# A sandwich of four layers: another order of the steps of the four engines

### What does this kernel compute?

```python
x = x + _layernorm(_L0_attn_ref(_layernorm(x), ...))   # state-space block, N = 64
x = x + _layernorm(_L0_ffn_ref(_layernorm(x), ...))    # dense 256x256 plus a rank-32 term
x = x + _layernorm(_L1_attn_ref(_layernorm(x), ...))   # one-head softmax attention
x = x + _layernorm(_L1_ffn_ref(_layernorm(x), ...))    # ternary weights, hidden 1024, relu squared

# state-space block
dA = jnp.exp(A * Delta)
dB = (dA - 1.0) / (A + EPS) * B_t
Ct = jnp.concatenate([ones, jnp.cumprod(dA, axis=1)[:, :-1, :]], axis=1)
z = dB / (Ct + EPS)
s = jnp.cumsum(z, axis=1)
Y = jnp.einsum('bln,dn->bld', Ct * (Ct * s), Wo) + bo

# last block
h = _bitlinear(x, w_fc) + gate * (x @ v.T @ fast_b.T @ u.T)
r = jnp.maximum(h, 0.0)
return _bitlinear(r * r, w_proj)
```

### What was edited?

Only the eight lists are changed; the functions that run the steps are the same. Each list keeps its steps and holds them in another order. Since PSUM banks follow the PE list, the order in which banks are used moves with it. The diff:

```diff
--- before.py
+++ after.py
@@ -34,66 +34,67 @@
 
 
 PE_FIRST = steps("""
-    ssm_T.0 wo_T.0 rank_T.0 l0_xT.0 lin.0 l0_xT.1 qk_v.0 l0_xT.2 o_T.0 l0_proj.0 u_T.0 l0_xT.3 v_T.0 u_fast.0
-    l0_proj.1 fc_T.0 fc_T.1 pr_T.0 pr_T.1 pr_scales.0 u_sum.0 l0_out.0 l0_out.1 l0_out.2 l0_out.3 f0_xT.0
-    f0_xT.1 f0_out.0 f0_out.1 f0_xT.2 f0_xT.3 f0_out.2 f0_out.3 a_xT.0 a_xT.1 a_xT.2 a_xT.3 G.0 G.1 V.0 V.1
+    ssm_T.0 l0_xT.0 l0_xT.1 wo_T.0 rank_T.0 l0_xT.2 lin.0 l0_xT.3 qk_v.0 l0_proj.0 o_T.0 l0_proj.1 u_T.0 v_T.0
+    u_fast.0 fc_T.0 l0_out.0 l0_out.1 fc_T.1 l0_out.2 pr_T.0 pr_T.1 pr_scales.0 l0_out.3 u_sum.0 f0_xT.0 f0_xT.1
+    f0_out.0 f0_out.1 f0_xT.2 f0_out.2 f0_xT.3 f0_out.3 a_xT.0 a_xT.1 a_xT.2 a_xT.3 G.0 G.1 V.0 V.1
 """)
 PE_STEPS = steps("""
-    scores.0 scores.1 l0_xT.0 scores.2 l0_xT.1 l0_xT.2 l0_proj.0 pv.0 l0_xT.3 l0_proj.1 scores.3 pv.1 scores.4
-    scores.5 wo.0 pv.2 pv.3 scores.6 scores.7 pv.4 wo.1 l0_out.0 l0_out.1 pv.5 l0_out.2 wo.2 pv.6 f1_xT.0 pv.7
-    f1_xT.1 wo.3 low.0 f1_xT.2 l0_out.3 fc.0 fc.1 f0_xT.0 f1_xT.3 fc.2 low.1 fc.3 f0_xT.1 f0_out.0 fc.4 f0_out.1
-    fc.5 fc.6 f0_xT.2 f0_xT.3 fc.7 f0_out.2 f0_out.3 a_xT.0 proj.0 a_xT.1 proj.1 proj.2 a_xT.2 a_xT.3 proj.3 G.0
+    scores.0 scores.1 l0_xT.0 scores.2 l0_xT.1 pv.0 l0_xT.2 l0_xT.3 l0_proj.0 l0_proj.1 scores.3 pv.1 scores.4
+    scores.5 wo.0 pv.2 scores.6 pv.3 pv.4 scores.7 wo.1 pv.5 l0_out.0 wo.2 pv.6 l0_out.1 f1_xT.0 pv.7 l0_out.2
+    f1_xT.1 wo.3 low.0 f1_xT.2 l0_out.3 fc.0 fc.1 f1_xT.3 fc.2 f0_xT.0 f0_xT.1 low.1 f0_out.0 fc.3 f0_out.1 fc.4
+    fc.5 fc.6 f0_xT.2 f0_out.2 f0_xT.3 fc.7 proj.0 f0_out.3 a_xT.0 a_xT.1 proj.1 proj.2 a_xT.2 proj.3 a_xT.3 G.0
     G.1 V.0 V.1
 """)
 ACT_FIRST = steps("""
-    softplus_A.0 ssm_T.0 w_hi.0 wo_T.0 rank_T.0 fc_sums.0 lin.0 l0_xT.0 l0_xT.1 qk_v.0 o_T.0 l0_xT.2 l0_proj.0
-    u_T.0 l0_xT.3 pr_sums.0 l0_proj.1 abs.0 exp.0 ln.0 v_T.0 ct.0 dA.0 u_fast.0 fc_T.0 w_hi.1 fc_T.1 pr_T.0
-    pr_T.1 l0_out.0 pr_scales.0 u_sum.0 l0_out.1 w_hi.2 l0_out.2 l0_out.3 l0_norm_y.0 l0_norm_y.1 l0_norm_y.2
-    f0_xT.0 l0_norm_y.3 f0_xT.1 f0_out.0 f0_out.1 f0_xT.2 f0_xT.3 f0_out.2 f0_norm_y.0 w_hi.3 f0_out.3
-    f0_norm_y.1 f0_norm_y.2 a_xT.0 f0_norm_y.3 w_hi.4 a_xT.1 a_xT.2 a_xT.3 G.0 G.1 V.0 V.1
+    softplus_A.0 l0_xT.0 ssm_T.0 w_hi.0 wo_T.0 rank_T.0 l0_xT.1 l0_xT.2 fc_sums.0 lin.0 qk_v.0 l0_xT.3 o_T.0
+    l0_proj.0 u_T.0 l0_proj.1 pr_sums.0 v_T.0 abs.0 exp.0 u_fast.0 ln.0 fc_T.0 w_hi.1 ct.0 dA.0 l0_out.0
+    l0_out.1 l0_out.2 fc_T.1 pr_T.0 l0_norm_y.0 l0_norm_y.1 l0_norm_y.2 pr_T.1 pr_scales.0 l0_out.3 f0_xT.0
+    l0_norm_y.3 u_sum.0 f0_xT.1 f0_out.0 w_hi.2 f0_xT.2 f0_out.1 f0_norm_y.0 f0_out.2 f0_xT.3 f0_norm_y.1
+    f0_out.3 f0_norm_y.2 a_xT.0 w_hi.3 f0_norm_y.3 a_xT.1 a_xT.2 w_hi.4 a_xT.3 G.0 G.1 V.0 V.1
 """)
 ACT_STEPS = steps("""
-    scores.0 p_hi.0 l0_xT.0 scores.1 l0_xT.1 l0_xT.2 p_hi.1 scores.2 l0_proj.0 l0_xT.3 l0_proj.1 pv.0 abs.0
-    p_hi.2 exp.0 ln.0 pv.1 scores.3 p_hi.3 ct.0 scores.4 dA.0 wo.0 p_hi.4 pv.2 scores.5 p_hi.5 a_norm_y.0 pv.3
-    scores.6 pv.4 p_hi.6 wo.1 l0_out.0 l0_out.1 scores.7 pv.5 p_hi.7 a_norm_y.1 wo.2 pv.6 a_norm_y.2 l0_out.2
-    f1_xT.0 pv.7 l0_norm_y.0 f1_xT.1 wo.3 l0_norm_y.1 low.0 a_norm_y.3 l0_out.3 f1_xT.2 l0_norm_y.2 fc.0 sq.0
-    sq_hi.0 f0_xT.0 f1_xT.3 fc.1 l0_norm_y.3 fc.2 low.1 sq.2 sq_hi.1 f0_xT.1 f0_out.0 fc.3 sq_hi.2 fc.4 f0_out.1
-    sq_hi.3 sq.4 f0_norm_y.0 fc.5 f0_norm_y.1 sq_hi.4 f0_xT.2 fc.6 f0_xT.3 sq.6 fc.7 f0_out.2 sq_hi.5 sq_hi.6
-    a_xT.0 f0_out.3 f0_norm_y.2 sq_hi.7 f0_norm_y.3 a_xT.1 a_xT.2 a_xT.3 f1_norm_y.0 f1_norm_y.1 G.0 G.1
-    f1_norm_y.2 f1_norm_y.3 V.0 V.1
+    scores.0 p_hi.0 l0_xT.0 scores.1 p_hi.1 l0_xT.1 scores.2 l0_xT.2 pv.0 l0_xT.3 p_hi.2 l0_proj.0 l0_proj.1
+    abs.0 exp.0 ln.0 pv.1 scores.3 p_hi.3 ct.0 dA.0 scores.4 scores.5 wo.0 p_hi.4 pv.2 p_hi.5 scores.6 p_hi.6
+    pv.3 pv.4 a_norm_y.0 scores.7 wo.1 pv.5 l0_out.0 p_hi.7 wo.2 a_norm_y.1 pv.6 a_norm_y.2 f1_xT.0 l0_out.1
+    pv.7 l0_norm_y.0 f1_xT.1 l0_norm_y.1 wo.3 l0_out.2 low.0 a_norm_y.3 l0_out.3 f1_xT.2 fc.0 l0_norm_y.2 sq.0
+    fc.1 f1_xT.3 l0_norm_y.3 f0_xT.0 f0_xT.1 sq_hi.0 fc.2 low.1 sq_hi.1 sq.2 fc.3 f0_out.0 sq_hi.2 f0_out.1 fc.4
+    sq_hi.3 f0_norm_y.0 fc.5 f0_xT.2 f0_norm_y.1 sq.4 f0_xT.3 f0_out.2 sq_hi.4 fc.6 sq_hi.5 fc.7 sq.6
+    f0_norm_y.2 f0_out.3 a_xT.0 sq_hi.6 a_xT.1 sq_hi.7 f0_norm_y.3 a_xT.2 f1_norm_y.0 a_xT.3 G.0 G.1 f1_norm_y.1
+    f1_norm_y.2 V.0 V.1 f1_norm_y.3
 """)
 DVE_FIRST = steps("""
-    l0_stat.0 l0_norm.0 ssm_norm.0 l0_stat.1 take.0 A_coef.0 l0_norm.1 l0_stat.2 w_lo.0 o_perm.0 v_norm.0
-    l0_stat.3 l0_norm.2 fc_scale.0 l0_xT.0 l0_norm.3 l0_xT.1 u_gate.0 l0_xT.2 biggest.0 l0_xT.3 fc_sign.0
-    pr_scale.0 delta.0 scales.0 cum.0 num.0 pr_sign.0 rden.0 z.0 s.0 w.0 xs.0 u_parts.0 l0_ystat.0 l0_ystat.1
-    h_bound.0 l0_ystat.2 v_parts.0 f0_stat.0 w_lo.1 l0_ystat.3 f0_stat.1 f0_norm.0 f0_xT.0 f0_norm.1 f0_stat.2
-    f0_stat.3 f0_norm.2 f0_xT.1 f0_norm.3 f0_ystat.0 f0_xT.2 f0_ystat.1 f0_xT.3 f0_ystat.2 f0_ystat.3 a_stat.0
-    a_stat.1 a_norm.0 h_scale.0 w_lo.2 a_xT.0 a_stat.2 a_stat.3 a_norm.1 w_lo.3 a_norm.2 a_norm.3 w_lo.4 a_xT.1
-    a_xT.2 a_xT.3 G.0 G.1 V.0 V.1
+    l0_stat.0 l0_stat.1 l0_stat.2 l0_norm.0 ssm_norm.0 take.0 l0_norm.1 A_coef.0 l0_norm.2 l0_xT.0 w_lo.0
+    l0_stat.3 l0_xT.1 l0_norm.3 o_perm.0 l0_xT.2 v_norm.0 fc_scale.0 u_gate.0 l0_xT.3 biggest.0 fc_sign.0
+    delta.0 pr_scale.0 cum.0 scales.0 rden.0 num.0 z.0 s.0 w.0 xs.0 pr_sign.0 u_parts.0 l0_ystat.0 l0_ystat.1
+    l0_ystat.2 f0_stat.0 l0_ystat.3 f0_stat.1 f0_norm.0 f0_stat.2 f0_xT.0 f0_norm.1 h_bound.0 v_parts.0 w_lo.1
+    f0_norm.2 f0_stat.3 f0_xT.1 f0_ystat.0 f0_xT.2 f0_ystat.1 f0_norm.3 f0_xT.3 a_stat.0 f0_ystat.2 a_norm.0
+    a_stat.1 f0_ystat.3 a_norm.1 h_scale.0 a_stat.2 a_xT.0 a_stat.3 w_lo.2 a_norm.2 a_xT.1 a_norm.3 w_lo.3
+    w_lo.4 a_xT.2 a_xT.3 G.0 G.1 V.0 V.1
 """)
 DVE_STEPS = steps("""
-    l0_stat.0 l0_stat.1 scores.0 l0_norm.0 scores.1 rinv.0 l0_norm.1 l0_stat.2 p_lo.0 l0_norm.2 l0_xT.0 l0_xT.1
-    scores.2 l0_stat.3 l0_xT.2 l0_norm.3 p_lo.1 rinv.1 l0_xT.3 pv.0 p_lo.2 rinv.2 scores.3 delta.0 cum.0 pv.1
-    scores.4 p_lo.3 rinv.3 scores.5 rden.0 a_ystat.0 num.0 z.0 rinv.4 pv.2 p_lo.4 s.0 rinv.5 pv.3 w.0 scores.6
-    xs.0 p_lo.5 rinv.6 scores.7 pv.4 p_lo.6 a_ystat.1 l0_ystat.0 f1_stat.0 pv.5 l0_ystat.1 p_lo.7 a_ystat.2
-    f1_norm.0 rinv.7 pv.6 f1_stat.1 f1_xT.0 f1_stat.2 f1_norm.1 pv.7 f1_norm.2 f1_xT.1 a_ystat.3 l0_ystat.2
-    low.0 f0_stat.0 l0_ystat.3 f1_stat.3 f0_norm.0 f1_norm.3 f0_stat.1 f0_xT.0 f1_xT.2 f1_xT.3 f0_norm.1 sq_lo.0
-    low.1 f0_stat.2 sq_lo.1 f0_xT.1 f0_ystat.0 f0_stat.3 sq_lo.2 f0_ystat.1 f0_norm.2 sq_lo.3 f0_norm.3 a_stat.0
-    f0_xT.2 sq_lo.4 f0_xT.3 a_norm.0 f0_ystat.2 a_stat.1 sq_lo.5 a_xT.0 f0_ystat.3 a_norm.1 proj.0 sq_lo.6
-    sq_lo.7 f1_ystat.0 a_stat.2 proj.1 a_stat.3 a_norm.2 a_xT.1 a_norm.3 f1_ystat.1 proj.2 a_xT.2 a_xT.3
-    f1_ystat.2 proj.3 f1_ystat.3 G.0 G.1 V.0 V.1
+    l0_stat.0 scores.0 l0_norm.0 l0_stat.1 scores.1 l0_norm.1 p_lo.0 l0_stat.2 l0_stat.3 scores.2 l0_norm.2
+    l0_xT.0 l0_xT.1 l0_norm.3 rinv.0 l0_xT.2 l0_xT.3 rinv.1 p_lo.1 p_lo.2 rinv.2 pv.0 scores.3 delta.0 cum.0
+    pv.1 scores.4 p_lo.3 scores.5 rden.0 num.0 rinv.3 pv.2 p_lo.4 rinv.4 z.0 a_ystat.0 scores.6 p_lo.5 s.0 w.0
+    rinv.5 pv.3 p_lo.6 pv.4 scores.7 xs.0 f1_stat.0 a_ystat.1 pv.5 l0_ystat.0 p_lo.7 rinv.6 a_ystat.2 f1_norm.0
+    rinv.7 pv.6 f1_stat.1 f1_xT.0 l0_ystat.1 f1_norm.1 pv.7 f1_stat.2 f1_xT.1 f0_stat.0 a_ystat.3 f1_norm.2
+    low.0 l0_ystat.2 f0_stat.1 f1_stat.3 f1_xT.2 f1_norm.3 l0_ystat.3 f0_norm.0 f0_norm.1 f1_xT.3 f0_xT.0
+    f0_stat.2 sq_lo.0 f0_xT.1 low.1 sq_lo.1 f0_stat.3 f0_ystat.0 sq_lo.2 f0_norm.2 f0_ystat.1 sq_lo.3 f0_norm.3
+    f0_xT.2 a_stat.0 a_stat.1 f0_xT.3 f0_ystat.2 a_norm.0 sq_lo.4 sq_lo.5 a_norm.1 f0_ystat.3 a_xT.0 proj.0
+    sq_lo.6 sq_lo.7 a_stat.2 proj.1 a_stat.3 a_norm.2 a_xT.1 f1_ystat.0 a_norm.3 f1_ystat.1 proj.2 a_xT.2
+    f1_ystat.2 a_xT.3 G.0 G.1 proj.3 f1_ystat.3 V.0 V.1
 """)
 POOL_FIRST = steps("""
-    l0_stat.0 l0_stat.1 l0_stat.2 l0_stat.3 fc_below.0 all_big.0 pr_below.0 den.0 l0_ystat.0 l0_ystat.1 l0_add.0
-    l0_add.1 l0_ystat.2 f0_stat.0 l0_add.2 l0_ystat.3 f0_stat.1 l0_add.3 f0_stat.2 f0_stat.3 all_h.0 f0_ystat.0
-    f0_ystat.1 f0_add.0 f0_add.1 a_stat.0 f0_ystat.2 f0_ystat.3 f0_add.2 f0_add.3 a_stat.1 a_stat.2 a_stat.3
+    l0_stat.0 l0_stat.1 l0_stat.2 l0_stat.3 fc_below.0 all_big.0 den.0 pr_below.0 l0_ystat.0 l0_ystat.1
+    l0_ystat.2 l0_add.0 l0_add.1 f0_stat.0 l0_add.2 l0_ystat.3 f0_stat.1 f0_stat.2 l0_add.3 all_h.0 f0_stat.3
+    f0_ystat.0 f0_add.0 f0_ystat.1 a_stat.0 f0_add.1 f0_ystat.2 a_stat.1 f0_ystat.3 f0_add.2 f0_add.3 a_stat.2
+    a_stat.3
 """)
 POOL_STEPS = steps("""
-    l0_stat.0 l0_stat.1 l0_stat.2 l0_stat.3 den.0 a_ystat.0 a_add.0 a_ystat.1 f1_stat.0 l0_ystat.0 a_ystat.2
-    a_add.1 a_add.2 f1_stat.1 f1_stat.2 l0_ystat.1 l0_add.0 a_ystat.3 l0_ystat.2 a_add.3 f0_stat.0 l0_add.1
```

(8 more changed lines are left out.)

### What did one profiled run look like?

The page is one execution under the profiler, slowest core; times in us unless marked ns, Lnnn a source line. Parts: engine busy times, 40 slices in busy tenths (PEclk is TensorE's granted clock), DMA queues, the critical chain, the costliest instruction groups (busy, mean ns, idle before and its releaser), DMA issues.

```text
span 638.4 us, 9869 instructions
## 1 busy us (share of the span) xinstructions
PE 502.8 (79%) x3216; PEld 337.3 (53%) x3216; DVE 467.9 (73%) x1222; ACT 378.8 (59%) x611; POOL 297.4 (47%) x490
## 2 busy tenths in 40 slices
PE   4916352878988889879978889789979799997894
PEld 2616231544775466446754476356844565675353
DVE  5749646386988987658978795759889786657563
ACT  3756424258667883458567755376678746464772
POOL 2531718020357896211386885203478981015336
PEclk9967585799999999989999999999999999999898
DMA  7200001015440002136410011244400002643001
GB/s 229 74 1 0 1 2 66 0 34 67 84 82 2 2 2 99 38 66 84 83 34 0 1 64 52 55 61 88 83 2 1 1 13 68 107 85 60 2 1 66
DMA packets 76314, 29.63 MB, mean 46 GB/s; under 512 B 70482, under 2 KB 72932, under 8 KB 76260
## 3 DMA queue, kind: packets, MB, share of 16 engines
q1 hardware_dynamic: 76260, 28.93, 20.9%
HBM read 7.95 MB, written 4.19 MB: 19 GB/s over the span
## 4 chain that ended last, share of the span: by engine, by line
PE 31%; DVE 24%; ACT 16%; POOL 14%; issue 12%; SPq 1%; DMA 1%; POOLq 0%; ACTq 0%; DVEq 0%
PE ps_S L601 14%; PE ps_T L601 5%; DVE nmax L1276 3%; PE ps_F L601 3%; DVE xn_f L1179 2%; ACT pr L949 2%; ACT xn_f L848 2%; PE ps_T L707 2%; PE ps_F L609 2%; DVE st_f L1167 2%; DVE r L1301 2%; POOL xf L1375 1%; DVE st_ay L1167 1%; DVE xT_f L1193 1%; POOL ve_f L1361 1%
## 5 line engine op out<-in xcount | busy, mean ns | idle before, releaser
L601 PE MATMUL ps_S<-xT_a,gT 128*128 128x512 f16 x384 | 86.7, 379 | 7.6 <-ACT pr L913 4.0
L601 PE MATMUL ps_S<-xT_b,t_fc 128*128 128x512 f16 x256 | 68.8, 392 | 11.1 <-DVE tT L1272 11.0
L609 PE MATMUL ps_F<-ident,xn_f 128*128 128x128 f32 x192 | 34.3, 307 | 53.3 <-DVE xn_f L1179 44.1
L707 PE MATMUL ps_T<-vv,pT 128*128 128x256 f16 x512 | 62.3, 276 | 4.3 <-DVE on L1287 2.6
L601 PEld LDWEIGHTS ps_S<-xT_a,gT 128*128 128x128 f16 x384 | 36.6, 98 | 52.1 <-ACT pr L913 6.8
L913 ACT ACTIVATE pr<-ps_S,nmax,c_qk 128x1024 f32<-128x1024 f32 x32 | 38.4, 1200 | 34.5 <-DVE nmax L1279 34.5
L601 PE MATMUL ps_T<-t_pr,r 128*128 128x256 f16 x512 | 57.9, 273 | 1.1 <-DVE r L1301 1.1
L609 PEld LDWEIGHTS ps_F<-ident,xn_f 128*128 128x128 f32 x192 | 24.4, 156 | 64.8 <-issue 43.4
L707 PEld LDWEIGHTS ps_T<-vv,pT 128*128 128x128 f16 x512 | 50.0, 99 | 15.3 <-DVE on L1287 4.1
L601 PEld LDWEIGHTS ps_T<-t_pr,r 128*128 128x128 f16 x512 | 49.8, 98 | 7.7 <-issue 1.3
L601 PEld LDWEIGHTS ps_S<-xT_b,t_fc 128*128 128x128 f16 x256 | 24.9, 100 | 41.9 <-DVE tT L1272 9.8
(11 more groups left out here) (265 smaller groups left out, 1307.3 us busy)
## 6 DMA issues: line engine op xcount, KB each, us to landing
xin<-in_L_attn_x SPq DMA_DIRECT2D x8, 512.0 KB, 3.7
out<-xb SPq DMA_DIRECT2D x16, 256.0 KB, 2.3
r<-in_L_ffn_w_fc SPq DMA_DIRECT2D x1, 1024.0 KB, 7.1
r<-in_L_ffn_w_proj SPq DMA_DIRECT2D x1, 1024.0 KB, 5.8
pT<-p_part SPq DMA_TRANSPOSE x64, 3.1
p_part<-in_L_ffn_W SPq DMA_DIRECT2D x1, 256.0 KB
xb<-in_L_attn_wq SPq DMA_DIRECT2D x1, 256.0 KB, 2.9
xb<-in_L_attn_wk SPq DMA_DIRECT2D x1, 256.0 KB, 3.3
```

The costliest lines, as they stand in the source:

```text
L601: last = pe.matmul(dst, lhsT, rhs, start=(n == 0), stop=(n == len(terms) - 1))
L609: last = pe.transpose(bank[:, k * D + t * P:k * D + (t + 1) * P], xn[:, tile, k * P:(k + 1) * P], ident[:, :])
L707: pe.matmul(out, pT[:, j % 2, HI, q, :], vv[:, r, q, :], start=(q == 0 and r == HI), stop=False)
```

### How long did it take before?

| | before |
|---|---|
| time, median of 3 (lowest to highest) | 639.77 us (636.83 to 641.31) |
| profiled execution | 640.18 us |
| its span | 638.4 us |
| PE busy | 502.8 us (79%) |
| DVE busy | 467.9 us (73%) |
| ACT busy | 378.8 us (59%) |
| POOL busy | 297.4 us (47%) |
| chain that ended last | PE 31%, DVE 24%, ACT 16%, POOL 14%, issue 12% |

### What did the forecast say?

It took the chain of waits between engines, each busy 47% to 79%, as the bound, so order matters, not work: 639.8 - 4.6 (Pool collisions) - 3.0 (first batch) = 632.2 us, predicted as 632, range 620 to 646.

### What happened to the run time?

Faster: a run takes 4.2% less time than it did.

The new order takes 613.11 us (median of 4 runs, 611.01 to 614.43). The kernel before, run on the same chip, takes 640.48 us (636.83 to 641.31). The ratio is 0.958, with a 95% interval of 0.9532 to 0.9628, so the change makes the kernel about 4% faster. The span of the profiled execution fell from 638.4 to 611.9 us, by 26.5 us.

What follows compares the result with a forecast made beforehand.

Steps and rivals of the forecast that it cites:

- The first step: Loop, where DVE's sq_lo meets Pool's squares and residual adds: small Pool operations cost 9.2 us, half counted as gain, 4.6 us.
- longer DVE passes: sq_lo at 1525 against 1214 ns, about 10 us over 32 passes; most of it can hide in DVE's idle time.
- The drift that the prediction feared: Loop queues drift from the planned order and separated steps wait for each other, so only 4.6 of 9.2 us counted.
- The second step: Start of each loop pass: no gain counted; pv.0, moved up on PE, appeared only as a possible stall.
- the risk: In-order queues stall at moved-up pv.0 (PE) and xs (DVE), 3 us a batch: about 649 us; slower by over 1%: 0.18.
- The third term: First batch: l0_proj.1 ahead of u_fast on PE, cum right after delta: 5.0 us, less 2 given back, 3.0 us.

### Why was the prediction wrong?

The forecast was 632 us, in a range of 620 to 646 us; the kernel takes 613.1 us. The direction was right, and the size was short by 19 us, from two steps. Three parts of a pass of the loop serve to tell them: the start, from DVE's first row maximum of the attention scores to its fourth; the middle, to the first write of `tT`, the operand of the rank term in the last block; and the late part, to the next pass. All sums are over the three passes.

The first step was the sum for the collisions of DVE with Pool. Three small operations of Pool in each pass of the loop, each of 1.08 to 1.47 us instead of 0.20 us, were taken for the whole of what the collisions cost on the chain, 9.2 us; half of it was counted off because queues drift and steps kept apart wait for each other, which left 4.6 us. Measured, the late part of the pass, where DVE's subtractions for the squares (`sq_lo`) meet Pool's squares and residual adds, gained 10.7 us (205.1 to 194.4 us). This gain hangs on Pool's passes: with Pool's squares and its residual adds of the state-space block nearly left out, the old and the new order need 193.7 and 194.0 us for the same part. Collisions are a part of it, with numbers on the chain: before, two norms took 3.21 instead of 0.73 us in the second pass and a `sq_lo` pass 2.29 instead of 1.2 us right behind them, and in the first and third pass `sq_lo` took 2.92 us. The prediction said that such longer DVE passes mostly hide in idle time; these did not. The rest can be Pool's own time on the chain, such as a square of 1.86 us that is on it only before; the two were not separated. The sum was also short on Pool's side: the same passes hold a fourth small operation of 1.13 us on the chain in the late part and one of 1.08 us in the start. Had nothing been halved, 9.2 us would have come close to 10.7 us by luck, since small Pool operations of 1.08 and 1.56 us are still on the chain of the new order.

The drift that the prediction feared exists, but not in the full change. With only the late part in the new order, behind the old middle, the `sq_lo` passes were as short as in the full change (1226 ns) and the kernel gained 2.4 us, since DVE waited 2.53 us for a residual add of Pool. The new middle begins this add about 6 us earlier against `tT`, and the late part finds its input ready.

The second step was one that the sum put at nothing: the start of the pass. The prediction named it only as the risk, as `pv.0` (the product of the first tile's attention weights with the values) was moved up on PE and might wait there for its transposed probabilities. It does wait, for 1.08 and 0.40 us, but before, PE stood 2.53 us at about that place for DVE, with `pv.0` behind. With `pv.0` ahead of the transposes of the last two pairs, and with the statistics of the last pair ahead of the third row maximum on DVE, the start of the pass falls from 22.5 to 18.3 us, 12.8 us over three passes. About 0.9 us a pass of it is a collision too: before, Pool's operation of 1.08 us beside a DVE pass held back the norm that PE waited for. Some 4.8 us are lost again in the middle, which gets longer behind a new start, so about 8 us remain. With the start and the lists for the first batch put back in the old order the kernel takes 624.98 us instead of 613.11. From the first to the fourth scores PE gains 4.0 us in one pass; 2.5 us are idle time and 1.5 us are matmuls that ran at a granted clock of 0.92 instead of 1.00, since the clock fell behind the gap.

The third term, 3.0 us for the first batch, was about right: the first row maximum comes 2.3 us earlier (131.8 to 129.6 us). The parts of it were not. The second l0 projection starts 4.63 us earlier on PE (30.26 to 25.63 us), but `delta`, the step it leads to on DVE, starts 1.28 us later (39.24 to 40.52), since ACT now has `pr_sums`, `v_T` and `u_fast` between the steps that lead to it. The gap from the end of `delta` to the start of `cum` fell from 3.1 to 0.8 us. `cum` itself, a scan with two SBUF inputs, took 2.18 us before, with a pass of Pool that started at the same time, and takes 1.22 us after, without one. So `cum` ends 2.0 us earlier.

So the main cause of the 26.5 us is double. Start and middle gain 12.0 us, most of it because PE no longer stands behind DVE at the start of each pass. The late part gains 10.7 us because DVE is no longer held up by Pool's squares and residual adds, by collisions or by waits for them. First batch and last batch give 2.3 and 1.5 us.

### What carries over to other kernels?

Where a diff reorders several in-order queues, cut the pass into parts by landmarks that both versions keep, and in each part look for the engine that stands still with ready work behind it in its list; the reason given for a new order need not be where its gain is. Exchange the parts as well: a landmark on one engine can move a gain from one part to the next, as here 4.8 us of the start's gain came back as a longer middle. A change of order is worth what all of its parts give together: here single parts gave 5.3 and 2.4 us and the whole 27 us. To price what one engine's passes cost another, leave them nearly out in both orders and compare; the part of the difference that then vanishes hung on these passes, by collisions and by their own time in the queue together.

### What did the runs show of the hardware?

A norm (`TENSOR_SCALAR`, one SBUF input, float32) is held up by Pool's passes as the subtraction with two SBUF inputs is: two norms took 3.21 us beside Pool's square and adds and 0.73 us elsewhere. Pool's smallest operations, of 128x2, are held too: 1.08 us instead of 0.20 us beside a DVE pass of 1.2 us, and up to 1.47 us where a norm stood ahead of that pass, on the chain of the kernel before. A scan of DVE with two SBUF inputs took 2.18 us beside a pass of Pool and 1.22 us without. The granted clock of PE fell to 0.73 and 0.61, between its levels of 1.2 and 2.4 GHz on average, right behind a stretch of 4.00 us in which PE was busy for 1.47 us, and was 1.00 again 5 us later; the 16 matmuls behind the wait of 2.53 us took 2.98 instead of 1.92 us.
